# A hand-scheduled four-layer graph kernel on eight cores: 34 opening transpositions left out, and the later steps in a new order around two small transfers

## The chip, the cores and the metric

One Trainium2 chip, all 8 of its cores (two dies, cores 0 to 3 and 4 to 7). Every core runs the same program on 4 of the 32 samples. The metric is the device time of the slowest core in microseconds, a median over several executions.

## What is computed

The reference, cut to what matters (`softmax`, `layernorm` and the products are the usual ones; `adj` is 256x256, `x` is 32 samples of 256x512):

```python
for layer in (0, 1, 2, 3):
    h = relu(layernorm(x))
    x = x + f[layer](h)

def f0(h):                       # attention, wq and wk are vectors
    q, k = wq @ h, wk @ h
    att = softmax(leaky_relu(q[None, :] + k[:, None]), axis=-1)
    return relu(adj @ (h @ att.T) + bm[:, None])

def f1(h):                       # and f3, with other weights
    zl, zg, v = h @ W_lang.T, h @ W_grav.T, h @ W_V.T
    A_l = relu(normed(zl) @ normed(zl).T) * not_eye
    A_g = exp(-dist2(zg, zg) / (2 * sigma**2)) * not_eye
    K = w * row_stochastic(A_l * adj) + (1 - w) * row_stochastic(A_g * adj)
    return (K @ v) @ W_O.T

def f2(h):
    return (adj * adj).T @ h + bias
```

## The kernel before

Each core takes its 4 samples in two pairs. Within a pair one sample lives in slot a and one in slot b, and each slot has its own buffers (`xs_a`, `zz_b`, ...) and four PSUM banks (`bank_a`, `bank_b`). There is no loop: each engine works through a list of steps written out by hand in the table `ORDER` (lines 42 to 94), one list for each of TensorE (`pe`), VectorE (`dve`), ScalarE (`act`), GpSimd (`pool`) and for the loads that SyncE issues (`load`). An engine never takes a step ahead of the one before it in its list. Semaphores between the engines make each step wait for its data.

A step's name is read like this. The first letter is the sample: `a` and `b` are the first pair, `A` and `B` the second pair, in slots a and b, and `W` is work on the weights. The digit is the layer, or for `W` the matrix or set of matrices. Then come the step's letters and, for some, a part. The names that matter here:

- Layer 0 (attention): `BS`, `ST` statistics of the layer norm, `H`, `N` the normed sample, `QA`, `QK`, `Q`, `QM` the two vectors, `AH` the product with adj, `UV`, `EV`, `E`, `EH` the exponentials, `AT` the attention product, `OT`, `OM`, `RS` its result, `X` the sum into `xs`.
- Layers 1 and 3: `T` the transposed sample, `G` and `L` the projections by `w_grav` and `w_lang` (TensorE line 663, ScalarE line 942 and VectorE lines 1147 and 1151 split each result into a high and a low half), `GG` and `GL` the two Gram products (lines 683 to 691), `DG` and `DL` the norms from their diagonals (lines 1163 to 1178), `TG`, `TL`, `RL` what is added to the Gram products, `RW`, `RL`, `BG`, `K` the row-stochastic kernel K on VectorE (lines 1184 to 1220), `V` the values (line 736), `KT` K transposed, `Y` K times the values.
- Layer 2: `S` the product with adj squared (line 549 on TensorE), `H`, `N` its input.
- Weights: layer 3's three matrices (`lang3`, `grav3`, and `vo3`, the product of V and O) are too large to stay in SBUF in fp32. They come twice, four parts of 256 KB each, through two tiles `late_tile` in turn. The first pass (`LX`) only finds the largest absolute value of each part (`MX`, VectorE line 1274) and then of all three matrices (`W3MF`, line 1293). The second pass (`LS`) splits each part with the scale into a high half (`HI`, ScalarE line 1031) and a low half (`LO`, VectorE line 1333). A load into a tile waits until VectorE is done with the part that was there.

Between the two passes the largest value has to be found across the 128 partitions. This is `W3BC` in the list of loads (function `turn_late_max`): SyncE waits for `W3MF`, stores `abs_max` (128x3 values, 1.5 KB) to DRAM (line 522), waits until it has landed, and loads it back to every partition as `late_rows` (192 KB, line 525). VectorE's step `W3SC` (function `find_scale`, line 1306) waits for that load and gives the scale. `W3FA` (function `factors`, 13 small instructions, lines 1343 to 1359) works out what else depends on it. The second pass begins after `W3SC`. These are the two small late transfers.

In VectorE's list `W3MF` stands behind `a1V1`, `W3SC` behind `a2ST`, directly ahead of `b1G0`, and `W3FA` far behind, between `a3L1` and `a3DG`. In the list of loads the second pair's sample `B0X` stands ahead of vo3's first pass, and the bias row `W0B` among the second pass's parts.

At the start TensorE's first step is `W0WU` (function `warm_up`, line 784): 34 transpositions of the unit matrix into a bank, which nothing reads. Then it turns adj (`W0TA`, line 792), as soon as adj has landed, turns the first maxima (`W0MR`, line 804), and begins the product of V and O (`W3PF`, `W3PR`, line 813).

Of the kernel before, what the change touches and what calls it, by code (L numbers as in the profile page):

```python
# [19 lines left out]
P = 128  # L20
# [29 lines left out]
        b0OT a1L0 a1L1 a1GG b1T a1GL a1TG a1V0 a1TL a1RL a1V1 b1G0 a1KT a1V2 a1V3 b1G1 a1Y0 a1Y1 b1L0 b1L1  # L50
        b1GG b1GL b1TG b1V0 b1TL b1RL A0QA A0AH0 a2S A0AH1 b1V1 b1KT b1V2 b1V3 A0QK b1Y0 b1Y1 B0QA B0AH0 B0AH1
        a3T a3G0 a3G1 b2S B0QK a3L0 a3L1 a3GG b3T a3GL b3G0 b3G1 a3TG a3V0 a3TL a3RL a3V1 b3L0 b3L1 a3KT a3V2
        a3V3 b3GG b3GL a3Y0 a3Y1 b3TG b3V0 A0AT0 b3TL b3RL A0AT1 A0AT2 A0AT3 b3V1 A0OT b3KT b3V2 b3V3 b3Y0
        b3Y1 A1T B0AT0 B0AT1 B0AT2 B0AT3 A1G0 B0OT A1G1 A1L0 A1L1 A1GG A1GL B1T A1TG A1V0 A1TL A1RL B1G0 B1G1
        A1V1 A1KT A1V2 A1V3 B1L0 A1Y0 A1Y1 B1L1 B1GG B1GL B1TG B1V0 B1TL B1RL A2S B1V1 B1KT B1V2 B1V3 B1Y0 A3T
        B1Y1 A3G0 A3G1 A3L0 B2S A3L1 A3GG A3GL B3T A3TG A3V0 A3TL B3G0 A3RL B3G1 B3L0 B3L1 B3GG B3GL A3V1 B3TG
        B3V0 B3TL B3RL B3V1 A3KT A3V2 A3V3 B3KT B3V2 B3V3 A3Y0 A3Y1 B3Y0 B3Y1""",
# [4 lines left out]
        b0EV2 b0EH1 b0EV3 b0EH2 b0EH3 a1G0 b0OM0 b0OM1 a1G1 b0AT0 b0AT1 A0H0 a1L0 A0N0 A0H1 A0N1 a1L1 b1N0  # L62
        b1N1 b1T0 b1T1 a1CG a1CL a1EG a1KL a1V0 B0H0 B0N0 B0H1 a1KT b1G0 a1V1 b1G1 b1L0 a2H0 a2N0 b1L1 W5HI0
        b1CG b1CL W5HI1 a2H1 a2N1 A0QK b1EG W5HI2 b1KL A0AH0 W5HI3 A0AH1 b1V0 b1KT b1V1 W6HI0 B0N1 W6HI1 A0UV
        B0QK W6HI2 a3N0 a3N1 W6HI3 a3T0 a3T1 B0AH0 b2H0 b2N0 b2H1 W4HI0 B0AH1 A0EV0 a3G0 A0EV1 b2N1 W4HI1 a3G1
        a3L0 b3N0 b3N1 a3L1 B0UV b3T0 b3T1 W4HI2 W4HI3 a3CG A0EH0 A0EV2 A0EH1 a3CL b3G0 A0EV3 b3G1 A0EH2 a3EG
        b3L0 a3KL A0EH3 a3V0 B0EV0 b3L1 a3KT a3V1 b3CG b3CL B0EV1 B0EH0 B0EV2 B0EH1 a3ST b3EG b3KL A0OM0 A0OM1
        b3V0 A0AT0 A0AT1 B0EV3 b3KT b3V1 A1N0 A1N1 A1T0 A1T1 B0EH2 B0EH3 B0OM0 B0OM1 b3ST B0AT0 B0AT1 A1G0
        A1G1 A1L0 B1N0 B1N1 A1L1 A1CG A1CL B1T0 B1T1 B1G0 A1EG A1KL B1G1 A1V0 A1KT A1V1 B1L0 B1L1 A2H0 A2N0
        B1CG B1CL A2H1 A2N1 B1EG B1KL B1V0 B1KT B1V1 A3N0 A3N1 A3T0 A3T1 A3G0 B2H0 B2N0 B2H1 B2N1 A3G1 A3L0  # L70
        A3L1 B3N0 B3N1 A3CG A3CL B3T0 B3T1 A3EG A3KL B3G0 B3G1 B3L0 B3L1 B3CG B3CL A3V0 B3EG B3KL B3V0 A3KT
        A3V1 B3KT B3V1 A3ST B3ST""",
# [4 lines left out]
        A0ST b0Q a1T0 a1T1 W1FA b0E0 b0E1 b0E2 b0E3 W6MX0 b0E4 W6MX1 b0RS b0OM0 b0OM1 a1G0 W6MX2 b0X0 b1BS0  # L77
        b0X1 b1BS1 a1G1 b1ST a1L0 a1L1 B0BS0 B0BS1 B0ST a1DG W6MX3 W4MX0 a1DL b1T0 b1T1 a1RW a1RL a1BG a1K
        W4MX1 a1V0 W4MX2 a1KT a1V1 W4MX3 W3MF B0H0 A0H0 A0H1 a1Y0 a1Y1 a2BS0 a2BS1 a2ST W3SC b1G0 b1G1 b1L0
        b1L1 b1DG W5LO0 b1DL W5LO1 b1RW b1RL b1BG A0QM a2H0 a2H1 W5LO2 a2S0 a2S1 a3BS0 b1K a3BS1 W5LO3 A0AH0  # L80
        b1V0 A0AH1 b1KT b1V1 W6LO0 A0Q W6LO1 B0H1 a3ST b1Y0 b1Y1 b2BS0 b2BS1 b2ST W6LO2 W6LO3 a3T0 a3T1 W4LO0
        B0QM B0AH0 b2H0 b2H1 B0AH1 b2S0 b2S1 A0E0 b3BS0 b3BS1 b3ST a3G0 B0Q a3G1 W4LO1 a3L0 a3L1 W3FA a3DG
        b3T0 b3T1 A0E1 W4LO2 W4LO3 a3DL A0E2 a3RW a3RL a3BG A0E3 a3K a3V0 b3G0 b3G1 b3L0 b3L1 B0E0 a3KT a3V1
        b3DG b3DL a3Y0 a3Y1 B0E1 b3RW A0E4 b3RL b3BG A0RS A0OM0 A0OM1 b3K b3V0 A0X0 A0X1 A1BS0 A1BS1 b3KT b3V1
        A1ST B0E2 b3Y0 b3Y1 B0E3 B0E4 B0RS A1T0 A1T1 B0OM0 B0OM1 B0X0 B0X1 B1BS0 B1BS1 B1ST A1G0 A1G1 A1L0
        A1L1 A1DG A1DL B1T0 B1T1 A1RW A1RL A1BG A1K A1V0 A1KT A1V1 B1G0 B1G1 B1L0 A1Y0 A1Y1 A2BS0 A2BS1 A2ST
        B1L1 B1DG B1DL A2H0 A2H1 B1RW B1RL B1BG A2S0 B1K A2S1 A3BS0 A3BS1 A3ST B1V0 B1KT B1V1 A3T0 A3T1 B1Y0
        B1Y1 B2BS0 B2BS1 B2ST B2H0 A3G0 B2H1 A3G1 A3L0 B2S0 B2S1 B3BS0 B3BS1 B3ST A3L1 A3DG A3DL B3T0 B3T1
        A3RW A3RL A3BG B3G0 B3G1 B3L0 B3L1 B3DG B3DL A3K A3V0 B3RW B3RL B3BG B3K A3KT A3V1 B3V0 B3KT B3V1 A3Y0
        A3Y1 B3Y0 B3Y1""",  # L90
    "pool": """
        W0CO a0ST W0OF W0SQ b0ST a1ST A0ST W0SL b1ST B0ST a1DL a2ST b1DL a2AB0 a2AB1 a3ST b2ST b2AB0 b2AB1
# [1377 lines left out]
```

## Time and profile before

| | us |
|---|---|
| median of 3 runs | 316.38 |
| lowest and highest | 315.51, 329.82 |
| the profiled execution | 317.4 |
| its span on core 0, the slowest | 315.6 |
| its spans on cores 1 to 7 | 314.4, 311.6, 313.3, 314.5, 312.6, 313.6, 314.5 |
| mean granted TensorE clock, cores 0 to 7 | 0.983, 0.978, 0.989, 0.984, 0.983, 0.984, 0.984, 0.978 |

Some 1.8 us of the profiled execution lie outside the span (317.4 less 315.6). The profile gives each engine's busy time, the clock that was granted to TensorE (1.00 is 2.4 GHz, 0.50 is 1.2 GHz), and for each idle time of an engine what ended it. All times within the span are counted from its start.

### The profile page before, as it was taken

To read this page: it belongs to the slowest core of one execution; us is meant where nothing else is said; L and a number is where in the kernel's file an instruction comes from. 1 tells how busy PE (TensorE), PEld (TensorE's weight loads), DVE (VectorE), ACT (ScalarE), POOL (GpSimd) and SP (SyncE) were. 2 spreads that over 40 slices of the span, in tenths; PEclk is the share of its full clock that TensorE was granted. 3 is DMA by queue.
4 is the path that set the end of the run, shared out by engine and by line. 5 is a ranking of instruction groups with operands and counts; after the bars stand their busy time and mean duration, and the time that the engine had idled before them with its cause. 6 is when DMAs were issued, how large, how long until landed. Compare 5 with 4: busy or idle time off the path is not lost.

```text
span 315.6 us, 5406 instructions; the slowest of 8 cores (311.6 to 315.6 us)
## 1 busy us (share of the span) xinstructions
...
## 2 busy tenths in 40 slices
...
PEclk9999999999999788999999999999999999999999
...
GB/s 145 302 331 252 4 33 135 167 35 126 74 35 9 84 98 36 34 101 69 33 3 2 0 69 1 0 69 0 2 0 2 2 0 2 0 3 0 2 0 133
DMA packets 10377, 18.89 MB, mean 60 GB/s; under 512 B 1136, under 2 KB 1520, under 8 KB 10352
## 3 DMA queue, kind: packets, MB, share of 16 engines
...
q8 instruction: 16, 0.26, 0.3%
q14 instruction: 9, 0.07, 0.1%
...
## 4 chain that ended last, share of the span: by engine, by line
PE 59%; DVE 15%; issue 8%; DMA 7%; ACT 6%; POOL 3%; SPq 1%; DVEq 0%; ACTq 0%; POOLq 0%
PE bank_b L663 11%; PE bank_a L663 7%; PE bank_a L736 7%; PE bank_b L813 6%; PE bank_a L549 5%; DMA zz_a<-o 4%; PE bank_b L736 4%; PE bank_b L549 2%; DVE stats_a L1053 2%; DMA xin_b<-x 1%; POOL rstd_a L1381 1%; DVE stats_b L1053 1%; PE bank_a L707 1%; PE bank_b L609 1%; PE bank_a L609 1%
## 5 line engine op out<-in xcount | busy, mean ns | idle before, releaser
L663 PE MATMUL bank_a<-hT_a,w_grav_h 128*128 128x256 f16 x128 | 21.8, 273 | 0.7 <-ACT hT_a L933 0.7
L942 ACT ACTIVATE zz_b<-bank_b 128x512 f16<-128x512 f32 x16 | 9.4, 594 | 25.1 <-PE bank_b L663 25.1
L663 PE MATMUL bank_b<-hT_b,w_grav_h 128*128 128x256 f16 x128 | 21.9, 273 | 0.1
L663 PE MATMUL bank_a<-hT_a,w_lang_h 128*128 128x256 f16 x128 | 21.8, 273 | 0.0
L663 PE MATMUL bank_b<-hT_b,w_lang_h 128*128 128x256 f16 x128 | 21.8, 273 | 0.0
L736 PE MATMUL bank_b<-w_vo_h,hT_b 128*128 128x512 f16 x64 | 21.0, 379 | 0.0
L736 PE MATMUL bank_a<-w_vo_h,hT_a 128*128 128x512 f16 x64 | 21.0, 379 | 0.0
L1381 POOL TENSOR_TENSOR rstd_a<-var_in_a,minus_half 128x2 f32<-128x2 f32 x8 | 6.9, 867 | 101.2 <-DVE var_in_a L1064 101.2
L942 ACT ACTIVATE zz_a<-bank_a 128x512 f16<-128x512 f32 x16 | 9.4, 592 | 16.3 <-PE bank_a L663 16.3
L1381 POOL TENSOR_TENSOR rstd_b<-var_in_b,minus_half 128x2 f32<-128x2 f32 x8 | 6.7, 832 | 72.6 <-DVE var_in_b L1064 72.6
L663 PE MATMUL bank_a<-hT_a,w_lang_l 128*128 128x256 f16 x64 | 14.4, 273 | 0.0
L663 PE MATMUL bank_a<-hT_a,w_grav_l 128*128 128x256 f16 x64 | 14.4, 273 | 0.0
L663 PE MATMUL bank_b<-hT_b,w_lang_l 128*128 128x256 f16 x64 | 14.4, 273 | 0.0
L663 PE MATMUL bank_b<-hT_b,w_grav_l 128*128 128x256 f16 x64 | 14.4, 272 | 0.0
L813 PE MATMUL bank_b<-E_b 128*128 128x512 f32 x32 | 14.3, 596 | 0.0
L663 PEld LDWEIGHTS bank_a<-hT_a,w_grav_h 128*128 128x128 f16 x128 | 12.5, 98 | 2.5 <-issue 0.9
L663 PEld LDWEIGHTS bank_b<-hT_b,w_grav_h 128*128 128x128 f16 x128 | 12.5, 98 | 2.0 <-issue 0.4
L663 PEld LDWEIGHTS bank_b<-hT_b,w_lang_h 128*128 128x128 f16 x128 | 12.5, 98 | 1.9
L549 PE MATMUL bank_b<-vh_b,zz_b 128*128 128x512 f16 x32 | 10.2, 380 | 3.8 <-DVE zz_b L1227 3.8
L663 PEld LDWEIGHTS bank_a<-hT_a,w_lang_h 128*128 128x128 f16 x128 | 12.5, 98 | 1.5
L1147 DVE SCALAR_TENSOR_TENSOR zz_b<-bank_b,zz_b 128x512 f16<-128x512 f32 x16 | 11.0, 686 | 3.5 <-ACT zz_b L942 3.5
L1147 DVE SCALAR_TENSOR_TENSOR zz_a<-bank_a,zz_a 128x512 f16<-128x512 f32 x16 | 11.0, 685 | 2.7 <-ACT zz_a L942 2.6
...
## 6 DMA issues: line engine op xcount, KB each, us to landing
late_tile<-lang SPq DMA_DIRECT2D x8, 256.0 KB, 3.0
late_tile<-grav SPq DMA_DIRECT2D x8, 256.0 KB, 2.8
late_tile<-late_vo SPq DMA_DIRECT2D x8, 256.0 KB, 3.0
...
E_b<-v SPq DMA_DIRECT2D x2, 512.0 KB, 12.5
...
```

The lines of the kernel that those rows point to most:

```text
L549: mm = pe.matmul(to, left(a, t), right(b, t), start=start and n == 0, stop=stop and n == len(sums) - 1, skip_group_check=shared)
L609: pe.matmul(bank[s][mt][:, 0:C + 1], left, PT[s][0][:, nt, 0:C + 1], start=nt == 0, stop=False)
L663: mm = pe.matmul(to, w[a][:, dt, et * P:(et + 1) * P], hT[s][part][:, dt, :], start=part == 0 and b == 0 and e == 0 and n == 0, stop=part ...
L707: mm = pe.matmul(to[:, nt * C + mt * P:nt * C + (mt + 1) * P], half[s][:, mt, nt * P:(nt + 1) * P], ident[:], is_transpose=True, start=Fal ...
L736: mm = pe.matmul(bank[s][1 + half][:], hT[s][a][:, dt, half * P:(half + 1) * P], w[b][:, dt, :], start=dt == 0 and a == b, stop=dt == DT - ...
L813: mm = pe.matmul(bank[1][product_bank(tile)][:], staging[wv][kt // 2][:, kt % 2, dt * P:(dt + 1) * P], staging[wo][kt // 2][:, kt % 2, :], ...
L942: act.activation(z[s][0][:, 2 * half:2 * half + 2, :], bank[s][b0 + half][:], ACT.Copy, scale=1.0 / H_SCALE).then_inc(zh_done[s], 1)
L1053: a = dve.bn_stats(stats[s][:, f, ct, :], (xin if f else xs)[s][:, ct, :])
L1147: dve.scalar_tensor_tensor(z[s][1][:, 2 * half:2 * half + 2, :], bank[s][b0 + half][:], 1.0 / H_SCALE, z[s][0][:, 2 * half:2 * half + 2, : ...
L1381: pool.tensor_tensor(rstd[s][:, f, :], var_in[s][:, f, :], minus_half[:], ALU.pow).then_inc(done[s], 1)
```

## The change

The step `W0WU` and its function are gone, so TensorE's first instruction is the transposition of adj. All five lists of `ORDER` but the opening parts are written in a new order; no step is added, and none but `W0WU` is removed. The diff, cut to its core; of the table, the lines of loads and the end of VectorE's maxima stand for the rest:

```diff
 ORDER = {
     "load": """
...
-        A0X W6LX1 W4VO0 W4VO1 W6LX2 W6LX3 B0X W4LX0 W4LX1 W4LX2 W4LX3 W3BC W5LS0 W5LS1 W5LS2 W0B W5LS3 W6LS0
+        A0X W6LX1 W0B W4VO0 W6LX2 W6LX3 W4VO1 W4LX0 W4LX1 W4LX2 W4LX3 B0X W3BC W5LS0 W5LS1 W5LS2 W5LS3 W6LS0
...
     "pe": """
-        W0WU W0TA W0MR W3PF2 W3PF1 W3PF0 W3PR0 a0QA a0AH0 a0AH1 W3PR1 W3PR2 a0QK W1MR W3PR3 W4PR0 W4PR1 a0AT0
+        W0TA W0MR W3PF2 W3PF1 W3PF0 W3PR0 a0QA a0AH0 a0AH1 W3PR1 W3PR2 a0QK W1MR W3PR3 W4PR0 W4PR1 a0AT0
...
-            def warm_up(s, j, layer, n):
-
-                pe.wait_ge(pool_made, 3)
-                for k in range(34):
-                    pe.transpose(bank[1][2][:, 0:P], ident[:], ident[:])
-
...
-            run(pe, "pe", {"WU": warm_up, "TA": turn_adj, "MR": max_rows, "PF": first_halves, "PR": matrix_product,
+            run(pe, "pe", {"TA": turn_adj, "MR": max_rows, "PF": first_halves, "PR": matrix_product,
```

VectorE, before, from the late maximum to the first step behind the late scale (`abs_max<-part_max` is `W3MF`, `scratch<-late_rows` begins `W3SC`, the two rows on `zz_b` are `b1G0`):

```order
L1274 TENSOR_REDUCE part_max<-late_tile 128x1
L1293 TENSOR_REDUCE abs_max<-part_max 128x3
L1072 SCALAR_TENSOR_TENSOR h_b<-tmp_b,h_b 128x512
L1072 SCALAR_TENSOR_TENSOR h_a<-tmp_a,h_a 128x512 x2
L1241 SCALAR_TENSOR_TENSOR xs_a<-bank_a,v_unscale,xs_a 128x512 x2
L1053 BN_STATS stats_a<-xs_a 128x6 x2
L1061 BN_AGGR mv_a<-stats_a 128x2 x2
L1063 TENSOR_SCALAR minus_mean_a<-mv_a 128x2
L1064 TENSOR_SCALAR var_in_a<-mv_a 128x2
L1306 TENSOR_REDUCE scratch<-late_rows 128x3
```

VectorE, now, around the late maximum (all line numbers behind line 783 are 6 smaller in the changed kernel; the rows on `diag` and `dgg_a` are `a1DG`, those on `dgl_a` and `nrm_a` are `a1DL`):

```order
L1157 SCALAR_TENSOR_TENSOR diag,dgg_a<-bank_a,ident 128x128 x2
L1161 TENSOR_SCALAR bg_a<-dgg_a,two_c 128x2
L1268 TENSOR_REDUCE part_max<-late_tile 128x1 x2
L1287 TENSOR_REDUCE abs_max<-part_max 128x3
L1169 SCALAR_TENSOR_TENSOR diag,dgl_a<-zz_a,ident 128x128 x2
L1172 TENSOR_SCALAR nrm_a<-dgl_a,norm_floor 128x2
```

VectorE, now, around the late scale (the rows on `vh_a` are `a1V0` and `a1V1`; the first rows of `W3FA` end the piece, its last 10 follow, and then `b1G0`):

```order
L1221 SCALAR_TENSOR_TENSOR zz_a<-bank_a,vh_a 128x512
L1066 SCALAR_TENSOR_TENSOR h_a<-tmp_a,h_a 128x512
L1227 TENSOR_TENSOR zz_a<-bank_a,zz_a 128x512
L1221 SCALAR_TENSOR_TENSOR zz_a<-bank_a,vh_a 128x512
L1300 TENSOR_REDUCE scratch<-late_rows 128x3
L1301 TENSOR_SCALAR scratch<-scratch 128x3
L1302 TENSOR_SCALAR inv<-scratch 128x3
L1303 RECIPROCAL scale<-inv 128x3
L1337 TENSOR_SCALAR inv_gates<-small 128x1
L1338 TENSOR_SCALAR eps_gate<-small 128x1
```

The late maximum has moved from behind `a1V1` to between `a1DG` and `a1DL`, 19 rows up, and the late scale, which stood 8 rows behind the maximum, now stands 22 rows behind it, directly behind `a1V1`. `a1Y` and the statistics of a's layer 2 are now behind it instead of ahead.

TensorE, at slot b's norms in layer 1, before (`ident,rsl_b` is `b1RL`, `w_vo` is `b1V0`, `wqk` is `A0QA`):

```order
L736 MATMUL bank_b<-w_vo_l,hT_b 128x512
L736 MATMUL bank_b<-w_vo_h,hT_b 128x512
L707 MATMUL bank_b<-ident,zz_b 128x128 x4
L717 MATMUL bank_b<-ident,rsl_b 128x128 x2
L549 MATMUL bank_a<-wqk_h,h_a 128x2
L549 MATMUL bank_a<-wqk_l,h_a 128x2
```

And now (`w_vo` behind `b1RL` is `b1V1`, and the rows on `adj` are `a2S`):

```order
L717 MATMUL bank_b<-ident,rsl_b 128x128 x2
L736 MATMUL bank_b<-w_vo_h,hT_b 128x512
L736 MATMUL bank_b<-w_vo_l,hT_b 128x512
L736 MATMUL bank_b<-w_vo_h,hT_b 128x512 x2
L736 MATMUL bank_b<-w_vo_l,hT_b 128x512
L736 MATMUL bank_b<-w_vo_h,hT_b 128x512
L549 MATMUL bank_a<-h_a,adj_h 128x512
L549 MATMUL bank_a<-h_a,adj_l 128x512
```

The second pair's first steps, `A0QA` and `A0AH0`, are now behind `b1V3` instead of directly behind `b1RL`, and `b1V1` is what stands between b's norms and `a2S`. On VectorE `a2H0` and `a2H1`, on which the second half of `a2S` waits, are now ahead of b's `RW`, `RL` and `BG` and not behind them.

The loads, the two orders as one piece (a minus is before, a plus is now):

```order
 L514 DMA late_tile<-grav 128x512
+L491 DMA bias_row<-bias 128x512
 L530 DMA late_vo<-h_b 128x2x512
+L514 DMA late_tile<-grav 128x512 x2
 L530 DMA late_vo<-hT_b 128x2x512
-L514 DMA late_tile<-grav 128x512 x2
+L514 DMA late_tile<-late_vo 128x512 x4
 L476 DMA xin_b<-x 128x2x512
-L514 DMA late_tile<-late_vo 128x512 x4
 L522 DMA late_abs_max<-abs_max 128x3
 L525 DMA late_rows<-late_abs_max 128x384
```

vo3's four parts no longer wait behind the second pair's sample `xin_b`, and the bias row goes before the product is stored.

## Rows read from the trace of the kernel before

**Rows 1.** The page: the span and the granted clock in 40 slices.
```profile
span 315.6 us, 5406 instructions; the slowest of 8 cores (311.6 to 315.6 us)
PEclk9999999999999788999999999999999999999999
```

**Rows 2.** TensorE's waits, core 0: total us, times, longest us.
```profile
PE bank_b L683 <- DVE zz_b L1151: 4.8, 1, 4.8
...
PE bank_a L549 <- DVE h_a L1077: 2.6, 1, 2.6
```

**Rows 3.** VectorE's timeline, core 0: start, us, instruction, [idle before it, releaser].
```profile
81.60 0.23 DVE L1167 TENSOR_SCALAR bg_a<-dgg_a,two_c 128x2 f32<-128x2 f32 x1
...
93.09 0.69 DVE L1227 SCALAR_TENSOR_TENSOR zz_a<-bank_a,vh_a 128x512 f16<-128x512 f32 x1 [1.07 <-ACT vh_a L980]
93.70 0.68 DVE L1274 TENSOR_REDUCE part_max<-late_tile 128x1 f32<-128x512 f32 x1
94.67 0.17 DVE L1293 TENSOR_REDUCE abs_max<-part_max 128x3 f32<-128x12 f32 x1 [0.29 <-DVE part_max L1274]
...
105.43 0.66 DVE L1306 TENSOR_REDUCE scratch<-late_rows 128x3 f32<-128x384 f32 x1 [5.03 <-DMA late_rows<-late_abs_max]
...
152.70 0.69 DVE L1147 SCALAR_TENSOR_TENSOR zz_a<-bank_a,zz_a 128x512 f16<-128x512 f32 x1
```

**Rows 4.** SyncE's timeline, core 0: the two small late transfers are issued.
```profile
94.86 0.32 SPq L522 DMA_DIRECT2D late_abs_max<-abs_max  x1
99.93 0.32 SPq L525 DMA_DIRECT2D late_rows<-late_abs_max  x1
```

**Rows 5.** DMA issues: count, KB each, us from issue to landing.
```profile
late_tile<-lang SPq DMA_DIRECT2D x8, 256.0 KB, 3.0
...
late_rows<-late_abs_max SPq DMA_DIRECT2D x1, 192.0 KB, 5.5
...
late_abs_max<-abs_max SPq DMA_DIRECT2D x1, 1.5 KB, 5.0
```

**Rows 6.** Busy time by stretch, core 0 (x instructions), then clock, DMA share, GB/s.
```profile
core 0: us, PE busy (x) PEld busy (x) DVE busy (x) ACT busy (x) POOL busy (x), PEclk, DMA share, GB/s
60.00:93.70 33.70, 31.83 (x262) 25.05 (x260) 29.88 (x89) 24.55 (x43) 3.48 (x6) 1.00 0.21 63
61.02:62.89 1.87, 1.87 (x19) 1.67 (x18) 1.63 (x14) 1.81 (x3) 0.00 (x0) 1.00 0.00 0
93.70:152.70 59.00, 49.01 (x371) 34.55 (x369) 42.74 (x106) 29.37 (x52) 10.06 (x11) 0.91 0.27 58
102.84:107.69 4.85, 0.04 (x2) 0.01 (x1) 2.12 (x7) 0.67 (x2) 0.00 (x0) 0.90 0.41 28
107.69:113.29 5.60, 5.41 (x29) 3.89 (x30) 3.73 (x12) 1.56 (x3) 0.00 (x0) 0.50 0.26 94
120.70:123.35 2.65, 0.00 (x1) 0.00 (x1) 2.55 (x10) 1.11 (x3) 0.09 (x1) 1.00 0.00 0
123.35:126.76 3.41, 3.41 (x14) 2.03 (x15) 3.11 (x6) 0.00 (x0) 0.00 (x0) 0.56 0.33 82
140.00:160.00 20.00, 19.14 (x167) 15.81 (x166) 16.06 (x49) 14.90 (x28) 4.80 (x6) 1.00 0.20 54
```

**Rows 7.** TensorE's timeline in the opening, core 0.
```profile
1.61 6.89 PE L784 MATMUL bank_b<-ident 128*128 128x128 f32 x34 [1.61 <-POOL ident L1396]
9.58 0.63 PE L792 MATMUL bank_a<-ident,adj_sb 128*128 128x128 f32 x4 [1.08 <-DMA adj_sb<-adj]
10.45 0.40 PE L804 MATMUL bank_b<-ident,abs_max 128*128 128x128 f32 x2 [0.24 <-DVE abs_max L1286]
10.84 5.42 PE L813 MATMUL bank_b<-zz_a,t_ln_a 128*128 128x512 f32 x12
18.16 1.98 PE L813 MATMUL bank_b<-zz_a 128*128 128x512 f32 x4 [1.91 <-DMA zz_a<-o]
```

**Rows 8.** TensorE's timeline in the opening, core 2, and the clock in one stretch.
```profile
1.61 5.26 PE L784 MATMUL bank_b<-ident 128*128 128x128 f32 x34 [1.61 <-POOL ident L1396]
...
10.91 7.11 PE L813 MATMUL bank_b<-zz_a,t_ln_a 128*128 128x512 f32 x12 [0.58 <-DMA zz_a<-o]
...
11.63:15.05 3.42, 3.42 (x6) 1.54 (x5) 2.28 (x11) 0.68 (x2) 0.42 (x1) 0.56 1.02 352
```

More of the change, by code:

```diff
@@ L49 @@
         a0AT1 W2MR a0AT2 a0AT3 W4PR2 a0OT W4PR3 b0QA b0AH0 b0AH1 a1T b0QK a1G0 a1G1 b0AT0 b0AT1 b0AT2 b0AT3
[L50 to L57, printed above, removed]
+        b0OT a1L0 a1L1 a1GG a1GL b1T a1TG a1V0 a1TL a1RL a1V1 b1G0 a1KT a1V2 a1V3 b1G1 a1Y0 a1Y1 b1L0 b1L1
@@ new lines @@
+        b1GG b1GL b1TG b1V0 b1TL b1RL b1V1 a2S b1KT b1V2 b1V3 A0QA A0AH0 b1Y0 b1Y1 a3T A0AH1 B0QA B0AH0 B0AH1
+        A0QK b2S a3G0 a3G1 a3L0 b3T B0QK a3L1 a3GG a3GL b3G0 b3G1 a3TG a3V0 a3TL a3RL a3V1 b3L0 b3L1 b3GG a3KT
+        a3V2 a3V3 b3GL a3Y0 a3Y1 b3TG b3V0 b3TL b3RL A0AT0 A0AT1 A0AT2 A0AT3 A0OT b3V1 b3KT b3V2 b3V3 b3Y0 A1T
+        b3Y1 A1G0 B0AT0 B0AT1 B0AT2 B0AT3 A1G1 B0OT A1L0 A1L1 A1GG A1GL B1T A1TG A1V0 A1TL A1RL A1V1 B1G0 B1G1
+        A1KT A1V2 A1V3 B1L0 A1Y0 A1Y1 B1L1 B1GG B1GL B1TG B1V0 B1TL B1RL A2S B1V1 B1KT B1V2 B1V3 B1Y0 A3T B1Y1
@@ L58 @@
+        A3G0 A3G1 A3L0 B2S A3L1 A3GG A3GL B3T A3TG A3V0 A3TL A3RL B3G0 B3G1 B3L0 B3L1 B3GG B3GL A3V1 B3TG B3V0
+        B3TL B3RL B3V1 A3KT A3V2 A3V3 B3KT B3V2 B3V3 A3Y0 A3Y1 B3Y0 B3Y1""",
     "act": """
```

52 lines of the change are left out of this document (26 added, 26 removed).

## The prediction

> **What bounds the kernel now.** I read the page first. The granted clock stands at 9 in all slices but three, around 110 to 135 us, where it falls to 7 and 8 [rows 1]. TensorE is the engine that works nearly all the time elsewhere, so a place where it both idles and runs at half its clock is where time can be had. TensorE's waits come second: the longest of all is one wait of 4.8 us for VectorE's low half of `zz_b`, the next one of 2.6 us for `h_a` [rows 2]. Third comes VectorE's timeline ahead of that wait: it is itself idle for 5.03 us, until the DMA of `late_rows` has landed [rows 3]. SyncE's timeline says why: the store is issued at 94.86, at once behind the late maximum, and the load back only at 99.93, when the store has landed [rows 4]. They take 5.0 and 5.5 us, though the first carries 1.5 KB [rows 5]. Last come the stretches [rows 6]: TensorE has 0.04 us of work in the 4.85 us up to 107.69, then 5.60 us at clock 0.50, then a second idle time of 2.65 us and 3.41 us mostly at half clock.
>
> So in one stretch the kernel is bound by a round trip of two transfers between two VectorE steps only 8 rows apart, and everywhere else by TensorE with VectorE close behind: in 60.00 to 93.70 TensorE is busy 31.83 of 33.70 us (94%) and VectorE 29.88 (89%) [rows 6].
>
> **The change part by part.**
>
> *The late maximum and the late scale.* Before, from the end of `W3MF` (94.67 + 0.17 = 94.84) to the first use of the rows (105.43) 10.6 us pass. Now `W3MF` stands behind `a1DG` and two maxima. `a1DG` ends at 81.83 (81.60 + 0.23), with the three statistics of `B0` ahead of it that are now behind; two maxima at 0.68 and 0.17 for the whole make 83.4, and about 82 if what left its place pays for them [rows 3]. The rows would land 10.6 us later, at 92.6 to 94.0. `W3SC` now stands behind `a1V1`, which ended at 93.78 [rows 3]. The transfer and its user thus meet within half a microsecond, and the 5.03 us of VectorE go. Nothing holds up the transfers on SyncE: `xin_b` is ahead of them now, but waits only for b's sum `b0X1`, which is before `a1DG` on VectorE.
>
> What TensorE loses there before, by rows 6:
> - the idle time up to 107.69: 4.85 - 0.04 = 4.8 us;
> - the work at clock 0.50: 5.41 us that takes 2.7 us at full clock, so 2.7 us;
> - the idle time at 120.70: 2.65 us. Its end is `h_a`, which VectorE now makes ahead of b's `RW`, `RL`, `BG`, and `b1V1` covers what is left;
> - the work from 123.35, mostly at half clock: 3.41 us, so 1.7 us.
>
> Together 11.9 us, the most that the known losses give. What comes in their place is the question, as nothing can be had beyond what the two busy engines need. I price the stretch from 93.70 to 152.70, where VectorE reaches `a3G0`, by each engine.
> - TensorE: 49.0 us busy, less 2.7 and 1.7 for the clock, is 44.6 us of work. At the fill of 60.00 to 93.70 (0.94) that takes 47.2 us instead of 59.0: 11.8 us less.
> - VectorE: 42.7 us busy. From ahead of `a3G0` the last maximum and the whole one (0.9) and `A0H0` and `A0H1` (two at some 0.7) are gone to before 93.70; `W3FA` (1.6, the same 13 instructions of `W1FA` in 61.02 to 62.89), one more low half (0.7), `b3T0` (0.7) and `B0Q` (0.4) are new there, and `A0E0` (0.7) is gone. That is 43.1 us. At the fill of 60.00 to 93.70 (0.89) it takes 48.6 us: 10.4 us less.
>
> VectorE gives the smaller number, and the two engines' gaps need not fall together, so I take 10.0 us. The bounds: VectorE at the fill of 140.00 to 160.00 (16.06 of 20.00, 0.80) would need 53.9 us, 5.1 us less than now; TensorE with no gap at all 44.6, 14.4 us less.
>
> *Ahead of the stretch.* Two maxima more stand ahead of b's layer-1 statistics and three of `B0`'s steps fewer ahead of `a1DG`. On `b0X0`, `a1G1` and the Gram product behind it this costs between nothing and 2 x 0.68 = 1.4 us; TensorE has `a1L0` and `a1L1` to work on meanwhile. I take 0.3 us. The four loads of vo3 go ahead of `xin_b`; the statistics that read it now stand behind `a1K`, so its later start is covered. The bias row moves to an idle queue and costs nothing.
>
> *The second pass of weights* starts with the scale, some 11 us earlier (106.7 to 95). Two tiles in turn, a load of 3.0 us [rows 5] and a high and a low half of 0.7 us each are 4.4 us for two parts, so eight parts (lang3, grav3) can be ready 18 us later, at 113. VectorE's list, not the loads, decides, and the fill above has it. I add nothing.
>
> *Behind 152.70* the lists hold the same steps in nearly the same order. TensorE is idle for 0.86 of the 20 us up to 160 [rows 6], so there is little to win or lose: 0, from -1.5 to +1.5.
>
> *The transpositions left out.* They run from 1.61 to 8.50 and adj is there at 9.58 [rows 7]: they are on no path, so their 6.89 us are not saved. What they may do is raise the clock. On core 0 one takes 203 ns on average (6.89 / 34), on core 2 155 ns (5.26 / 34), so part of them run slowly, and on core 0 the 12 matmuls behind them go at full speed (5.42 us) [rows 7, 8]. (The record of the clock says 1.00 all the while; I go by the durations.) Without them the product's first 12 matmuls begin at the low clock. Core 2 shows what a stretch at clock 0.56 does to them: 7.11 instead of 5.42 us, 1.7 us more [rows 8]. TensorE then waits for a DMA anyway, 1.91 us on core 0 [rows 7], which hides it. All twelve at half clock would cost 5.4 us, 3.5 beyond the wait; the other end is nothing. The transposition of adj and of the maxima, at half clock, delay the first scale by some 0.2 us. I take 0.3 us, nearest to core 2's row.
>
> Here the trace and a rule part. The rows show that the clock rises during the transpositions: 5.26 us for 34 on one core and 6.89 on the other can't both be one speed. The Trainium skill, "TensorE: Matmul & The Clock Gate", Part 4 (PE-mode transpose), says that transposes don't count as work for the clock gate in the way matmuls do. By that rule the 34 raise nothing and leaving them out costs 0 instead of 0.3 us; the trace does not agree with it.
>
> *The sum*, against the profiled execution of 317.4 us (span 315.6 [rows 1] and 1.8 outside): -10.0 + 0.3 + 0.3 = -9.4, so 308.0. The median shown is 316.38, 1.0 lower, and by the same difference it becomes 307.0 us.
>
> **The rivals.**
>
> *VectorE becomes the bound.* With the stall gone its 43.1 us must fit into under 49, with many handovers to ScalarE and back. For it: its fill is 0.80 in 140 to 160. Against: 0.89 in 60 to 93.70 with the same kind of steps. Price: the stretch gives 5.1 instead of 10.0, so -4.5 in all, 311.9 us.
>
> *The rows still come late.* `W3SC` stands ahead of `b1G0` and of `a1Y` now, so a late landing holds more than before. At 3 us late TensorE idles 3 us more and the clock may fall again (2.7 as in rows 6): 10.0 - 5.7 = 4.3, so 312.7 us. For it: there are about 0 us of slack by my reckoning. Against: both transfers have the DMA queues nearly to themselves.
>
> *Nearly everything comes back.* TensorE's own 11.8 and a little more, no cost in the opening: 12.5 less, 303.9 us. Against: both engines would have to fill better than in any stretch of rows 6.
>
> *Slower than before: the opening stays at half clock.* Without the transpositions TensorE starts cold at 9.58, and the short waits that follow (0.24, 1.91 us [rows 7]) could keep the clock down. Each microsecond of work at half clock costs half of it. The 9.4 us are used up when, beyond the 1.91 us of the wait, 22.6 us pass at half clock (half of it is 9.4 + 1.9), that is up to about 32 us; at half clock up to 50 us it is 20.2 - 1.9 - 9.4 = 8.9 more than before, 325 us. For it: on core 2 the clock fell in the middle of the opening in spite of the transpositions [rows 8]. Against: it was back for the matmuls behind that stretch.
>
> **How the numbers follow.** My forecast (304.5 to 309.5) 0.62; VectorE the bound 0.17; rows late 0.07; nearly everything 0.10; opening slow 0.04. The range leaves out the slow opening and the ends of the others: 302.5 to 312.3. A measurement of this kernel tells about 2% (6.3 us), so faster by over 2% means under 310.05: 0.62 + 0.10 and a quarter of the two middle rivals, 0.77. Slower by over 2% 0.04, and within 2% the rest, 0.19.
>
> **What would show each step.** Right: VectorE's wait for `late_rows` under 1 us; no stretch at clock 0.50 between 100 and 130; the step `a3G0` on VectorE near 143 instead of 152.70; the first twelve matmuls slower and TensorE's wait for the DMA behind them shorter by as much. VectorE the bound: no long wait, but many of 0.3 to 1 us on TensorE for VectorE between 100 and 150, and `a3G0` near 148. Rows late: a wait of 2 us or more ahead of `scratch`. The forecast is wrong if the stall is gone and the time is still above 312, or if the first full-speed matmul comes after 25 us.

## The result and the profile after

| | before | changed |
|---|---|---|
| device time, median | 315.94 us (4 runs, 315.2 to 329.82) | 307.78 us (4 runs, 307.16 to 350.05) |
| ratio, 95% interval | | 0.974 [0.971, 0.978] |
| profiled execution | 317.4 us, slowest core 315.6 | 307.68 us, slowest core 305.6 |

The medians here are of runs made side by side, hence 315.94 and not 316.38. The forecast was 307.0 us, in 302.5 to 312.3, and 308.0 for the profiled execution. In both kernels, in a part of the runs one die or both run some per cent slower at a lower clock; those runs, and such cores, are left out of every comparison of times below.

The page of the changed kernel first: the span and the granted clock in 40 slices.

```profile
span 305.6 us, 5337 instructions; the slowest of 8 cores (301.1 to 305.6 us)
...
PEclk9999999999999999999999999999999999999999
```

The 7 and the 8 of [rows 1] are gone. TensorE's waits on core 5 (the slowest) from 93.54 to 143.43 are the answer to [rows 2]; columns: total, times, longest.

```profile
PE bank_b L549 <- DVE h_b L1071: 1.3, 1, 1.3
PE bank_b L746 <- DVE zz_b L1214: 0.7, 1, 0.7
PE bank_a L637 <- ACT t_ln_a L843: 0.7, 2, 0.4
PE bank_b L687 <- DVE zz_b L1145: 0.5, 1, 0.5
PE bank_b L717 <- POOL rsl_b L1383: 0.4, 1, 0.4
```

The 4.8 us for the low half of `zz_b` and the 2.6 us for `h_a` are away; the longest that is left is 1.3. VectorE's timeline on that core, against [rows 3]:

```profile
80.72 0.23 DVE L1161 TENSOR_SCALAR bg_a<-dgg_a,two_c 128x2 f32<-128x2 f32 x1
80.86 1.27 DVE L1268 TENSOR_REDUCE part_max<-late_tile 128x1 f32<-128x512 f32 x2
82.42 0.17 DVE L1287 TENSOR_REDUCE abs_max<-part_max 128x3 f32<-128x12 f32 x1 [0.29 <-DVE part_max L1268]
```
The last of the maxima stands directly behind `a1DG` now. The rows come in further down:

```profile
93.54 0.67 DVE L1300 TENSOR_REDUCE scratch<-late_rows 128x3 f32<-128x384 f32 x1
...
143.43 0.68 DVE L1141 SCALAR_TENSOR_TENSOR zz_a<-bank_a,zz_a 128x512 f16<-128x512 f32 x1
```

There is no bracket behind `scratch`: VectorE did not wait for `late_rows` (5.03 us before). `a3G0` begins at 143.43 instead of 152.70. SyncE and the page's issues, against [rows 4, 5]:

```profile
82.61 0.32 SPq L522 DMA_DIRECT2D late_abs_max<-abs_max  x1
85.02 0.32 SPq L525 DMA_DIRECT2D late_rows<-late_abs_max  x1
```
```profile
late_rows<-late_abs_max SPq DMA_DIRECT2D x1, 192.0 KB, 4.4
...
late_abs_max<-abs_max SPq DMA_DIRECT2D x1, 1.5 KB, 2.4
```

The load is issued at 85.02 and lands 4.4 us later, at 89.4, which is 4.1 us ahead of its use. The stretches answer to [rows 6]: up to the scale, and from there to `a3G0`.

```profile
core 5: us, PE busy (x) PEld busy (x) DVE busy (x) ACT busy (x) POOL busy (x), PEclk, DMA share, GB/s
60.00:93.54 33.54, 32.30 (x271) 26.03 (x270) 31.67 (x101) 22.77 (x42) 5.47 (x8) 1.00 0.32 91
93.54:143.43 49.89, 46.37 (x382) 33.39 (x380) 43.24 (x118) 33.57 (x60) 12.67 (x13) 1.00 0.22 64
```

The second takes 49.89 instead of 59.00 us, at full clock; TensorE is busy 93% of it and VectorE 87%. TensorE's work in it is not the same as before: the transposition of b's sample for layer 3 (`b3T`) has moved from behind its end to before it. Core 0 before, then core 5 now:

```profile
156.28 1.04 PE L637 MATMUL bank_b<-ident,t_ln_b 128*128 128x128 f32 x8
```
```profile
140.91 1.16 PE L637 MATMUL bank_b<-ident,t_ln_b 128*128 128x128 f32 x8
```

The opening, TensorE's timeline on core 5, against [rows 7]:

```profile
8.25 1.09 PE L786 MATMUL bank_a<-ident,adj_sb 128*128 128x128 f32 x4 [8.25 <-DMA adj_sb<-adj]
9.12 0.65 PE L798 MATMUL bank_b<-ident,abs_max 128*128 128x128 f32 x2
11.83 7.97 PE L807 MATMUL bank_b<-zz_a,t_ln_a 128*128 128x512 f32 x12 [2.06 <-DMA zz_a<-o]
19.64 1.88 PE L807 MATMUL bank_b<-zz_a 128*128 128x512 f32 x4
```

The twelve matmuls take 7.97 instead of 5.42 us, and the four behind them no longer wait. They begin at 19.64 instead of 18.16.

### The profile page after: what moved, and what is told of

Same layout as the page of the kernel before. It is cut to its first block, busy times and chain, and to the rows that moved or that the text cites. A ratio compares the mean times of both kernels' runs of the same rounds, so it can differ in the third digit from the quotient of the medians.

```text
span 305.6 us, 5337 instructions; the slowest of 8 cores (301.1 to 305.6 us)
## 1 busy us (share of the span) xinstructions
PE 278.1 (91%) x2045; PEld 198.7 (65%) x2045; DVE 227.7 (75%) x624; ACT 163.0 (53%) x288; POOL 42.6 (14%) x61
## 4 chain that ended last, share of the span: by engine, by line
PE 57%; DVE 25%; issue 6%; ACT 4%; DMA 3%; POOL 3%; SPq 0%; DVEq 0%; POOLq 0%; ACTq 0%
PE bank_b L663 10%; PE bank_a L663 9%; PE bank_a L736 7%; PE bank_b L807 4%; PE bank_b L549 4%; PE bank_a L549 4%; PE bank_b L736 3%; DMA zz_a<-o 3%; DVE stats_a L1047 2%; PE bank_a L691 2%; POOL rstd_a L1375 2%; DVE h_b L1071 1%; PE bank_b L637 1%; PE bank_a L707 1%; PE bank_b L691 1%
## 5 line engine op out<-in xcount | busy, mean ns | idle before, releaser
L1375 POOL TENSOR_TENSOR rstd_a<-var_in_a,minus_half 128x2 f32<-128x2 f32 x8 | 7.8, 976 | 96.2 <-DVE var_in_a L1058 96.2
L1141 DVE SCALAR_TENSOR_TENSOR zz_a<-bank_a,zz_a 128x512 f16<-128x512 f32 x16 | 10.9, 684 | 5.1 <-ACT zz_a L936 5.1
L1141 DVE SCALAR_TENSOR_TENSOR zz_b<-bank_b,zz_b 128x512 f16<-128x512 f32 x16 | 10.9, 683 | 2.3 <-ACT zz_b L936 2.3
## 6 DMA issues: line engine op xcount, KB each, us to landing
E_b<-v SPq DMA_DIRECT2D x2, 512.0 KB, 11.1
```

Of the source, the lines that this page charges most:

```text
L1141: dve.scalar_tensor_tensor(z[s][1][:, 2 * half:2 * half + 2, :], bank[s][b0 + half][:], 1.0 / H_SCALE, z[s][0][:, 2 * half:2 * half + 2, : ...
L1375: pool.tensor_tensor(rstd[s][:, f, :], var_in[s][:, f, :], minus_half[:], ALU.pow).then_inc(done[s], 1)
```

## Experiments

The cores run apart by some microseconds, and the slowest sets the time. So beside the times I give the mean span of all cores with a granted clock above 0.95, over all runs of a kernel, and its distance to the same mean of the kernel before **on the same chip**. I call it "to before". Spans of single cores scatter by 0.9 to 1.7 us (standard deviation), and cores of one execution are not independent; I read nothing into differences under some 0.5 us. Runs 3, 4 and 6 have one time each, so there the spans carry the reading. There is no run 7.

| kernel | times, us | mean span (cores) | to before |
|---|---|---|---|
| 1 before, no transpositions | 315.12 to 318.03 | 312.31 (80) | -0.1 |
| 2 changed, with transpositions | 306.45 to 307.25 | 303.52 (50) | -8.9 |
| 3 early maximum and front half | 305.70 | 302.68 (36) | -9.8 |
| 4 late maximum, new rest | 319.63 | 316.42 (22) | +4.0 |
| 5 only the maximum early | 308.59, 309.62 | 305.81 (26) | -6.5 |
| 6 changed, maximum behind `a1K` | 314.72 | 310.52 (30) | -1.8 |
| 8 as 3, `a2H` early | 307.94 to 308.86 | 303.91 (30) | -8.4 |
| 9 changed, old `a2H` and `A0Q` | 309.05 to 311.44 | 306.64 (34) | -5.7 |
| 10 as 3, with transpositions | 305.77 to 307.12 | 302.91 (46) | -10.4 |
| 11 as 3, changed tail | 312.47 to 314.70 | 309.78 (44) | -3.5 |
| 12 changed, once more | 307.21 to 310.36 | 304.45 (48) | -8.9 |

The kernel before had 312.44 (94 cores) beside runs 1 to 4, 312.35 (44) beside 5 to 9 and 313.31 (84) beside 10 to 12: the third chip is 0.9 us slower.

The theory was: the stall is the round trip of the maximum, and moving `W3MF` to behind `a1DG` is what removes it. The rivals: the reordered steps do it, or the opening without the transpositions has a share in it.

### The transpositions alone (1, 2)

Run 1 is the kernel before with the list of TensorE shortened:

```diff
-W0WU W0TA W0MR W3PF2 W3PF1
+W0TA W0MR W3PF2 W3PF1
```

> The kernel before without its 34 opening transpositions, nothing else changed. If a short opening at the low clock is hidden by the DMA wait behind the first 12 product matmuls, as the prediction has it, those 12 take 6.8 to 8 us instead of 5.4 and the time is 0 to 1 us longer (316 to 317). If the opening costs what core 5 of the changed kernel suggests (the next four matmuls begin at 19.6 us, where before they began at 15.7 to 18.2), it is 1 to 2 us longer. If the transpositions only got in the way, it is the same or shorter.

Measured: ratio 1.002 [0.998, 1.006], mean span -0.1 us. On core 0:

```profile
8.95 1.08 PE L792 MATMUL bank_a<-ident,adj_sb 128*128 128x128 f32 x4 [8.95 <-DMA adj_sb<-adj]
9.83 0.64 PE L804 MATMUL bank_b<-ident,abs_max 128*128 128x128 f32 x2
10.35 6.23 PE L813 MATMUL bank_b<-zz_a,t_ln_a 128*128 128x512 f32 x12
16.98 1.98 PE L813 MATMUL bank_b<-zz_a 128*128 128x512 f32 x4 [0.40 <-DMA zz_a<-o]
```

The twelve take longer and the wait behind them shrinks from 1.91 to 0.40 us. Run 2 is the changed kernel with the transpositions back:

```diff
-W0TA W0MR W3PF2 W3PF1
+W0WU W0TA W0MR W3PF2 W3PF1
```

> The changed kernel with the 34 opening transpositions put back as TensorE's first step. Hidden opening: within 0.5 us of the changed kernel (307.3 to 308.3). Opening that costs: 1 to 2 us shorter than the changed kernel (305.8 to 306.8), with the first 12 product matmuls back at about 5.4 us and the product's next four beginning by 18.2 us on every core.

Measured: ratio 0.972 [0.966, 0.978], -8.9 us, as much as the changed kernel itself on the third chip (run 12). With the transpositions the twelve are fast again, 5.3 to 5.4 us on all eight cores, and TensorE waits for the same transfer (core 0):

```profile
1.61 6.86 PE L784 MATMUL bank_b<-ident 128*128 128x128 f32 x34 [1.61 <-POOL ident L1396]
...
8.96 5.32 PE L813 MATMUL bank_b<-zz_a,t_ln_a 128*128 128x512 f32 x12
16.26 1.98 PE L813 MATMUL bank_b<-zz_a 128*128 128x512 f32 x4 [1.98 <-DMA zz_a<-o]
```

So in both of these orders the transpositions change the mean span by nothing that these runs can tell. The slowest core is another matter. In the changed kernel the four matmuls begin at 19.64 us on core 5, in run 2 at 17.30 on the latest core; `a1G0` follows at 60.14 there and by 57.90 here. The times of run 2 are some 0.7 us lower (306.45 to 307.25 against 307.16 to 307.89), at the edge of what they can tell.

### The maximum and the order of the rest (3, 4, 5)

Run 3 has the changed lists up to `a1V1` on ScalarE and VectorE, up to `a1V3` on TensorE, the changed loads and POOL list, and behind them the order of the kernel before:

```diff
 # VectorE, against the changed kernel
-a1KT a1V1 W3SC W3FA b1G0 a1Y0 a1Y1 a2BS0 a2BS1 a2ST
+a1KT a1V1 B0H0 a1Y0 a1Y1 a2BS0 a2BS1 a2ST W3SC b1G0
...
-b1DL a2H0 a2H1 b1RW b1RL b1BG
+b1DL W5LO1 b1RW b1RL b1BG A0QM a2H0 a2H1
```

> The changed kernel's order up to a1V1 (late maximum behind a1DG, loads in the new order) and the order of before from there on, with the late scale behind a2ST and a2H behind b1BG. My theory: the round trip is over before VectorE reaches the scale at about 100 us, so its wait of 4.5 to 6 us is 0 and TensorE's wait of 4.8 us falls under 1 us, with no half clock at 107 to 113; the 2.65 us wait for h_a stays or shrinks. The time is 309 to 311.5, most of the gain. Rival (the rest of the new order does most of it, VectorE being the bound): 312 to 315.

Run 4 is the reverse: the maximum where it was, the changed order behind `a1V1`.

```diff
 # VectorE, against the changed kernel
-a1DG W4MX2 W4MX3 W3MF a1DL
+a1DG W6MX3 W4MX0 a1DL
...
-a1KT a1V1 W3SC W3FA b1G0
+a1KT a1V1 W4MX3 W3MF A0H0 A0H1 W3SC W3FA b1G0
```

> The reverse: the order of before up to a1V1, so the late maximum stays behind a1V1, then the changed kernel's order, in which the scale and b1G0 follow almost at once. My theory: VectorE waits 8 to 10 us for the rows in front of b1G0 and a1Y, TensorE runs out of work for 6 to 9 us at about 98 to 106 and falls to the low clock, and the time is 317 to 322, slower than before. Rival (VectorE bound, waits refilled): 312 to 316.

Measured: run 3 is 9.8 us below before, no less than the changed kernel. Its one time is 305.70, and I had expected 309 to 311.5: a miss, on the good side. Run 4 is 4.0 us above before, with 319.63 within the 317 to 322 expected. Run 4's waits of VectorE and of TensorE from 94 to 165 on core 0:

```profile
DVE scratch L1300 <- DMA late_rows<-late_abs_max: 9.7, 1, 9.7
```
```profile
PE bank_b L683 <- ACT zz_b L936: 9.0, 1, 9.0
PE bank_b L687 <- DVE zz_b L1145: 2.5, 1, 2.5
```

With only `A0H0` and `A0H1` between the maximum and `W3SC`, 9.7 of the round trip's 10.9 us stand in the open; the old order had 5.6 us of other work in it (105.43 - 5.03 - 94.84). So the new order of the rest, which has the early place of `W3SC` in it, is no gain by itself: without the early maximum it is a loss. That rest with `W3SC` at its old place was not tried. In run 3 TensorE still waits for `h_a`, 1.7 us instead of 2.6 (core 7, 94 to 145):

```profile
PE bank_a L549 <- DVE h_a L1071: 1.7, 1, 1.7
PE bank_a L663 <- ACT hT_a L927: 0.7, 1, 0.7
```

Run 5 moves the late maxima and `B0`'s three statistics (VectorE), with the changed loads and POOL list, and has no transpositions; ScalarE's list and the rest of TensorE's are the old ones:

```diff
 # VectorE, against the kernel before
-B0BS0 B0BS1 B0ST a1DG W6MX3 W4MX0 a1DL
+a1DG W4MX2 W4MX3 W3MF a1DL
...
-a1K W4MX1 a1V0 W4MX2 a1KT a1V1 W4MX3 W3MF
+a1K B0BS0 B0BS1 B0ST a1V0 a1KT a1V1
```

> The kernel before without its transpositions, with its own lists on TensorE and ScalarE. Moved are only the twelve late maxima with W3MF to where the changed kernel has them on VectorE, B0's three statistics behind a1K (with GpSimd's part of them), and the list of loads. If the early round trip alone is the cause, as e3 says, the undisturbed cores' spans are 302.5 to 304.5 us, like e3 (302.7) and the changed kernel (303.3), against 312.4 before. Rival (the new order of TensorE's and ScalarE's steps in layer 1 is needed to make room on VectorE): 306 to 310.

Measured: -6.5 us. I had expected 302.5 to 304.5 for the cores and got 305.81: a miss, and nearly the 306 to 310 of the rival, that the new order of layer 1 is needed too. The clock is full, but TensorE's waits on core 7 have one more than in run 3:

```profile
PE bank_a L549 <- DVE h_a L1071: 1.7, 1, 1.7
PE bank_a L549 <- DVE zz_a L1221: 1.6, 1, 1.6
```

So the early maximum, with the loads that go with it, brings 6.5 us, and the rest of the order ahead of `a1V1` some 3 more (5 against 3).

### The place of the maximum (6)

The changed kernel with `W3MF` eight steps further back, and all else as it is:

```diff
-a1DG W4MX2 W4MX3 W3MF a1DL A0H0 b1T0 b1T1 a1RW a1RL a1BG a1K B0BS0
+a1DG W4MX2 W4MX3 a1DL A0H0 b1T0 b1T1 a1RW a1RL a1BG a1K W3MF B0BS0
```

> The changed kernel with W3MF moved behind a1K, some 6.5 us later, nothing else. The scale comes 4 to 4.5 us behind it, the round trip takes 7 to 10.6 us. My theory: VectorE waits 3 to 6 us for the rows in front of b1G0, TensorE waits about as long less 1 us, and the undisturbed spans grow from 303.3 to 306 to 309. Rival (slack elsewhere takes the wait up): under 304.5.

Measured: 7.1 us above the changed kernel (-1.8 against -8.9), more than I expected. Core 7, 94 to 150:

```profile
DVE scratch L1300 <- DMA late_rows<-late_abs_max: 6.4, 1, 6.4
```
```profile
PE bank_b L683 <- ACT zz_b L936: 3.5, 1, 3.5
PE bank_b L687 <- DVE zz_b L1145: 2.4, 1, 2.4
```

VectorE's 6.4 us become 5.9 of TensorE's, and the clock of the run falls below 1 (0.987 to 0.995). On core 0 it reads:

```profile
86.81 0.16 DVE L1287 TENSOR_REDUCE abs_max<-part_max 128x3 f32<-128x12 f32 x1
...
97.25 0.67 DVE L1300 TENSOR_REDUCE scratch<-late_rows 128x3 f32<-128x384 f32 x1 [5.92 <-DMA late_rows<-late_abs_max]
```

From the start of the one to the use of the other without the wait are 97.25 - 5.92 - 86.81 = 4.5 us of other work; in the changed kernel 93.54 - 82.42 = 11.1. So 6.6 us less of distance cost 7.1 us. One group of instructions, moved by eight steps of a list, carries most of the change.

### The term for `h_a` (8, 9)

Run 8 gives run 3 the early `a2H0 a2H1`:

```diff
-W5LO1 b1RW b1RL b1BG A0QM a2H0 a2H1 W5LO2
+W5LO1 a2H0 a2H1 b1RW b1RL b1BG A0QM W5LO2
```

> e3 with one thing more: VectorE makes a's low halves a2H ahead of b1RW, as the changed kernel has it. In e3 TensorE waits 1.7 us for h_a. If that wait is on the path (the prediction priced its 2.65 us fully), it goes and the undisturbed spans fall from 302.7 to 301 to 301.7. Rival: a2H only pushes b's rows back by 1.3 us, and TensorE waits for those instead: 302.3 to 303.5.

Measured: no gain, rather 1.3 us slower than run 3 (-8.4 against -9.8), and at 303.91 above both ranges that I had given. The wait for `h_a` is gone on core 7, but two others have come:

```profile
PE bank_b L746 <- DVE zz_b L1214: 1.9, 1, 1.9
PE bank_b L549 <- DVE zz_b L1221: 0.9, 1, 0.9
```

Directly behind the first of them the clock falls, on five of the eight cores of the profiled execution. Core 7:

```profile
114.80 0.94 PE L746 MATMUL bank_b<-ident,zz_b 128*128 128x128 f32 x4 [1.88 <-DVE zz_b L1214]
```
```profile
115.40:118.80 3.40, 3.40 (x10) 1.28 (x9) 3.36 (x6) 0.60 (x1) 0.00 (x0) 0.50 0.27 77
```

Those five take 247.0 to 247.1 us from `a1G0` on TensorE to the end. The three that had the same wait and kept the full clock take 245.3 to 245.4, against 245.0 in run 3, where the wait for `h_a` of about the same length was followed by no fall. So the 1.3 us are mostly half clock behind the new wait. Why it came on five cores and not on three is open.

Run 9 takes the early `a2H` away from the changed kernel, and gives A's first projection its old place on TensorE:

```diff
 # TensorE
-b1RL b1V1 a2S b1KT b1V2 b1V3 A0QA A0AH0 b1Y0
+b1RL A0QA A0AH0 a2S b1V1 b1KT b1V2 b1V3 b1Y0
 # VectorE
-b1DL a2H0 a2H1 b1RW b1RL b1BG b1K
+b1DL b1RW b1RL b1BG a2H0 a2H1 b1K
```

> The changed kernel with A0QA and A0AH0 back directly behind b1RL, b1V1 behind a2S, and a2H behind b1BG. By the prediction the 2.65 us wait for h_a comes back: 2 to 3 us more than the changed kernel's 303.3 in the undisturbed spans (305.5 to 306.5). By e3, where the old order had no such price, 302.5 to 304.

Measured: 3.2 us slower than the changed kernel (-5.7 against -8.9). Its waits on core 7:

```profile
PE bank_b L549 <- DVE zz_b L1221: 2.5, 1, 2.5
PE bank_a L549 <- DVE h_a L1071: 1.6, 1, 1.6
```

That is about what the prediction's price of 2.65 us asks for, and 0.1 above the range expected. But run 9 moves two things, `a2H` and the projection, and most of its new waiting is the 2.5 us for `zz_b`. The same move of `a2H` gains nothing in one order and, with the projection, is worth 3.2 us in the other. These runs give it no price of its own.

### A better version (10, 11, 12)

Run 11 joins run 3's order up to the third layer's a with the changed kernel's order from there on. On ScalarE the seam is this:

```diff
 # ScalarE, against run 3
-W4HI1 a3G1 a3L0 b3N0 b3N1 a3L1 B0UV b3T0 b3T1
+W4HI1 b3N0 W4HI2 b3N1 b3T0 a3G1 a3L0 W4HI3 b3T1 a3L1 B0UV
```

> The version with the maximum early and the old order behind it (e3) up to the attention part of layer 3, and the changed kernel's order from there to the end; no transpositions. The theory (the early maximum and the order up to a1V3 give the gain; moving the scale directly behind a1V1 costs 0.6 to 0.9 us in the stretch; the changed tail behind a3G0 is worth about 0.9 us) expects cores at full clock with a mean span of 301.8 to 302.5 us (the changed kernel: 303.3) and fast runs of 305 to 306.5 us. The rival (the stretch gained in e3 is paid back by its tail, whatever the tail's order, since the engines are only out of step) expects a mean span of 302.7 to 303.5 us and fast runs of 306.5 to 308 us.

Measured: a mean span of 309.78, 7 us slower than run 3 or 10. Both expectations were wrong. The waits of core 1, and its stretches:

```profile
ACT t_ln_b L843 <- POOL shift_b L1377: 6.1, 1, 6.1
```
```profile
134.30:140.40 6.10, 3.94 (x31) 2.74 (x28) 5.61 (x20) 0.00 (x0) 2.18 (x3) 0.99 0.00 0
140.40:146.00 5.60, 4.09 (x18) 3.38 (x19) 2.69 (x11) 4.80 (x8) 0.00 (x0) 0.50 0.18 48
```

At the seam `b3N0` stands ahead of `a3G1` on ScalarE, while VectorE reaches b's statistics only at 137.47:

```profile
137.47 1.28 DVE L1047 BATCH_NORM_STATS2 stats_b<-xs_b 128x6 f32<-128x512 f32 x2
```

ScalarE has nothing to do for 6.10 us (x0), with work for a queued behind the waiting instruction, TensorE runs dry and its clock is at 0.50 behind it. The run says what a seam costs, and nothing on the value of the changed tail.

Run 10 is run 3 with the transpositions back:

```diff
-W0TA W0MR W3PF2 W3PF1
+W0WU W0TA W0MR W3PF2 W3PF1
```

> e3 and the 34 transpositions at the start. If they cost nothing beyond what they give to the first matmuls, the mean span of the cores at full clock stands at e3's 302.7 us, within 0.4; if leaving them out was part of the gain, it is 0.5 to 1.5 us above. The slowest core is where they could help: fast runs 0.3 to 0.8 us shorter than the e3 order without them.

Run 12 is the changed kernel, unchanged, beside them.

> The changed kernel itself on the same chip as the two before, as their measure: fast runs of 307.2 to 308 us, a mean span of 303 to 303.7 us over the cores at full clock.

Measured: run 10 has ratio 0.969 [0.965, 0.972], run 12 0.973 [0.969, 0.977]. The intervals overlap, but the mean spans are 302.91 and 304.45, 1.5 us apart on one chip, and the times of run 10 (305.77 to 307.12) all lie below those of run 12 (307.21 to 310.36). Run 10 beats both kernels, by 10.4 us the one before. Against run 3 (-9.8, on another chip) its transpositions cost nothing, as expected; the 0.6 us between them is too little to call a gain. The 0.3 to 0.8 us that I had expected in the times do not show (305.77 to 307.12 against run 3's 305.70). Run 12's 304.45 missed my 303 to 303.7, and its trace says why in part. VectorE, core 0:

```profile
92.27 0.70 DVE L1300 TENSOR_REDUCE scratch<-late_rows 128x3 f32<-128x384 f32 x1 [0.69 <-DMA late_rows<-late_abs_max]
```

On five cores VectorE waits here, 0.16 to 0.91 us. From the start of `a1G0` on TensorE to the end those that waited and kept the full clock took 246.0 to 246.7 us, the three that didn't 245.4 to 245.7. Run 3 and run 10 have `W3SC` some 6 us further back, wait for nothing there, and take 244.9 to 245.2 on all six cores of run 3 at full clock and on seven of run 10's.

A second place costs the changed order time, far behind the stretch. On cores 0 and 4 of the changed kernel TensorE works at half clock at about 240 us, behind a wait of 1.7 us for `zz_b`. Core 0:

```profile
239.70:243.10 3.40, 3.40 (x10) 1.19 (x9) 3.07 (x9) 0.56 (x1) 0.15 (x1) 0.50 0.00 0
```

These two take 163.9 and 164.0 us from `a3G0` to the end, the other six 162.1 to 162.2, so it costs 1.8 us where it comes. In the profiled executions it comes on 2 of 8 cores here, 4 of 8 in run 2 and 1 of 8 in run 12, and on none of the 14 cores of runs 3 and 10, which have the old order there and a wait of 1.5 us on core 7. That is another part of what runs 3 and 10 are ahead by. Why some cores keep the full clock behind the same wait is open.

## Why the prediction was right, and where not

The profiled execution went from 317.4 to 307.68: 9.7 us, where the sum had 9.4. The terms, from the traces of both kernels:

| term | predicted | measured |
|---|---|---|
| stretch from `a1V1` to `a3G0` | -10.0 | -9.1 (59.00 to 49.89) |
| ahead of it (`a1G0` to `a1RL` on TensorE) | +0.3 | -1.2 between the slowest cores, -1.0 on the others |
| opening, up to `a1G0` | +0.3 | +1.0 on the slowest core, -0.4 in the mean |
| behind `a3G0` | 0 | -0.8 between the slowest cores, -0.4 in the mean, which has the half clock at 240 us in it |
| outside the span | 0 | +0.3 (1.8 to 2.1) |

**The stretch.** This is the term that decides, and it was mis-sized by 0.9 us. VectorE's work was forecast at 43.1 us and is 43.24; its fill at 0.89 and is 0.87. TensorE's work was forecast at 44.6 us and is 46.37: the prediction missed `b3T` (1.16 us), which now stands inside the stretch, and a few products by `w_lang` more. At the fill of 60.00 to 93.70 [rows 6] that gives 49.1 us and not 47.2, beside VectorE's 48.8; 49.9 were taken. So the rule (the price of a stall removed is what the next busiest engine leaves) came near with VectorE, but the two engines were nearly equal, and these traces do not say which of them bound. The books close for TensorE like this: it idles 3.5 us instead of 10.0, 6.5 less; 4.4 us of half clock are gone; 1.8 us of work came in. Together 9.1. The -0.8 behind `a3G0` is for the most part the same work, missing there.

That the early maximum is the main cause is shown in four ways: moved with its loads alone it gives 6.5 of the 8.9 us (5), with the order ahead of `a1V1` and without the new rest 9.8 (3), without it and with the new rest the kernel loses 4.0 (4), and with it eight steps later 7.1 of the 8.9 us are lost (6).

**The second idle time.** The prediction booked 2.65 us, and 1.7 of half clock behind it, to `h_a` and gave it back with the early `a2H`. The sum came out, but as a reason this step is shown only in part. Against it: in run 3 `a2H` is where it was, the wait has shrunk by itself to 1.7 with no half clock behind it, and the total is not worse than the changed kernel's; moving it there gains nothing (8). For it: in the changed order the old places of `a2H` and the projection cost 3.2 us (9). The wait for `h_a` was partly an echo of the stall ahead of it.

**What the prediction did not list.** It put the gain of the stretch down to the maximum, to `A0H0` and `A0H1` leaving it, and to the lists behind it. Runs 5 and 3 show that 3 us come from the rest of the order ahead of `a1V1`: steps of ScalarE, one exchange on TensorE (`b1T` and `a1GL`), and on VectorE `A0H0`, `A0H1`, `b1ST` and `A0ST`. Which of those steps it is stays open; I did not try them apart.

**The rows' arrival.** Forecast at 92.6 to 94.0 with a round trip of 10.6 us, so about no slack. On core 5 the round trip took 6.8 us (82.61 to 89.4), and the rows were 4.1 us early. On cores 0, 3 and 6 they land 0.2 to 0.8 us ahead of their use (core 0: 81.19 and 8.2 make 89.4, used at 89.59), and on the third chip they were late by up to 0.91. So the slack does go to nothing on some cores, by the scatter of the transfers; the rival "rows late" (a wait of 2 us or more) did not occur, and below it cost some tenths.

**Opening.** The twelve matmuls take 6.81 to 7.97 us over the cores, against 5.3 to 5.4 (7.11 on one) before: the slowing forecast from core 2's row, and a little more. In the mean over the cores the wait behind them hides it, as argued (run 1: -0.1). On the slowest core it does not. There the twelve begin at 11.83, last 7.97 us, and leave no wait: the four behind them begin at 19.64, against 15.7 to 18.2 before and 17.30 at the latest in run 2. `a1G0` follows the start of the four by 40.5 us on this core and on five others, so what they lose is passed on. The term was +0.3 and is +1.0 between the slowest cores. The slower end of that rival (half clock up to 50 us) did not come: the four matmuls at 19.64 take 1.88 us, no more than the 1.98 of [rows 7].

**Ahead of the stretch.** Predicted +0.3. From `a1G0` to `a1RL` on TensorE it went from 25.4 us (25.6 on core 0) to 24.4 on every core, a gain of 1.0. I did not see it coming, and in run 5, which has the same maxima there but the old order on ScalarE and TensorE, it is 25.85. So the maxima and their loads cost about 0.5, and the new order gave 1.5.

**The clock rule.** The Trainium skill ("TensorE: Matmul & The Clock Gate", Part 4, PE-mode transpose) says that a transpose does not count as busy time for the clock in the way a matmul does. The traces here do not agree. In the kernel before, the 34 transpositions begin 213 ns apart at first and 109 ns apart at the end, on all eight cores. With them ahead, the twelve matmuls take 5.32 us on core 0 (run 2), without them 6.23 (run 1). They do raise the clock here.

**Rivals.** "VectorE the bound" (311.9): the fill stayed at 0.87, not 0.80, and no long row of small waits came. "Nearly everything" (303.9): not reached; the best versions, runs 3 and 10, took 305.70 and 305.77 us at the least.
